# A decoder layer: experts in three phases, four steps ahead, and input projections in two halves

**Trace summary.** The page is one execution under the profiler, slowest core; times in us unless marked ns, Lnnn a source line. Parts: engine busy times, 40 slices in busy tenths (PEclk is TensorE's granted clock), DMA queues, the critical chain, the costliest instruction groups (busy, mean ns, idle before and its releaser), DMA issues.

```text
span 164.5 us, 3893 instructions
## 1 busy us (share of the span) xinstructions
PE 145.1 (88%) x1271; PEld 96.7 (59%) x1272; DVE 130.0 (79%) x373; ACT 108.9 (66%) x247; POOL 80.5 (49%) x130
## 2 busy tenths in 40 slices
PE   6995989888989999999999899977894999999940
PEld 5363677333432333334333599867893999899920
DVE  6598668999588878887969159898989558899972
ACT  3136777667676876868587998945672688688700
POOL 7067101125783546464547445878453356436521
PEclk9999999999999999999999999999999599999996
DMA  5960434950123332222222015000000440100001
GB/s 159 240 266 0 191 105 139 230 186 14 56 66 79 85 92 73 64 68 64 64 68 64 4 56 203 2 4 0 0 0 0 102 159 4 32 4 0 0 0 32
DMA packets 7188, 12.23 MB, mean 74 GB/s; under 512 B 809, under 2 KB 2946, under 8 KB 7170
## 3 DMA queue, kind: packets, MB, share of 16 engines
q1 hardware_dynamic: 7170, 12.00, 24.0%
HBM read 10.93 MB, written 1.06 MB: 73 GB/s over the span
## 4 chain that ended last, share of the span: by engine, by line
PE 44%; DVE 23%; issue 15%; POOL 7%; ACT 5%; DMA 3%; POOLq 1%; SPq 0%; DVEq 0%; ACTq 0%
PE bank L924 9%; PE bank L939 8%; PE bank L819 5%; DVE region_j L1139 5%; DVE h_parts L1270 4%; PE bank L801 3%; PE bank L807 3%; DMA row<-rows 3%; PE bank L781 3%; PE bank L663 2%; PE bank L683 2%; DVE region_m L1261 2%; PE bank L676 2%; DVE region_p L1036 2%; POOL h_parts L442 1%
## 5 line engine op out<-in xcount | busy, mean ns | idle before, releaser
L1139 DVE CUSTOM_DVE_ANT_0 region_j<-bank,mbias 128x512 bf16<-128x512 f32 x64 | 41.5, 688 | 10.1 <-PE bank L781 9.4
L573 ACT ACTIVATE region_p<-bank 128x512 f32<-128x512 f32 x64 | 34.8, 600 | 15.1 <-PE bank L807 14.8
L939 PE MATMUL bank<-h_parts,split 128*128 128x256 f32 x216 | 38.8, 290 | 1.0 <-POOL h_parts L442 0.9
L924 PE MATMUL bank<-x_parts,split 128*128 128x256 f32 x216 | 38.8, 292 | 0.0
L939 PEld LDWEIGHTS bank<-h_parts,split 128*128 128x128 f32 x216 | 31.9, 197 | 1.9 <-POOL h_parts L442 1.5
L924 PEld LDWEIGHTS bank<-x_parts,split 128*128 128x128 f32 x216 | 31.4, 196 | 1.1 <-issue 0.8
L397 POOL TENSOR_TENSOR split<-raw,split 128x512 fp32r<-128x512 f32 x18 | 23.2, 1290 | 2.7 <-ACT split L491 2.5
L617 ACT ACTIVATE region_p<-bank,col 128x256 f32<-128x256 f32 x36 | 16.7, 466 | 7.6 <-PE bank L924 7.4
L442 POOL TENSOR_TENSOR h_parts<-region_m,h_parts 128x256 fp32r<-128x256 f32 x18 | 14.1, 782 | 14.6 <-DVE h_parts L1270 14.6
L819 PE MATMUL bank<-region_p,vx 128*16 128x256 f32 x256 | 19.4, 384 | 0.4 <-ACT region_x L510 0.3
L405 POOL CAST qx<-rowmax 128x4 bf16<-128x4 f32 x16 | 3.3, 207 | 33.4 <-DVE rowmax L1139 33.4
(11 more groups left out here) (147 smaller groups left out, 238.7 us busy)
## 6 DMA issues: line engine op xcount, KB each, us to landing
raw<-w SPq DMA_DIRECT2D x18, 256.0 KB, 2.7
region_p<-weights SPq DMA_DIRECT2D x8, 256.0 KB, 3.9
heads<-region_p SPq DMA_DIRECT2D x1, 768.0 KB, 3.3
kx<-heads SPq DMA_DIRECT2D x12, 64.0 KB
region_p<-ctx_w SPq DMA_DIRECT2D x1, 640.0 KB, 6.3
kx<-heads SPq DMA_DIRECT2D x12, 48.0 KB
region_m<-mask SPq DMA_DIRECT2D x1, 512.0 KB, 7.6
region_x<-x_t_w SPq DMA_DIRECT2D x1, 320.0 KB, 3.0
```

The lines of the kernel that those rows point to most:

```text
L573: act.activation(pt[:, (2 * r + s) % (2 * GH), 512 * j:512 * j + 512], a_bank(("T", r, j, s))[:, :], ACT.Exp, scale=HEAD_SCALE).then_inc(a ...
L924: mm = pe.matmul(bank[u % 4][:, 0:S], lhs[2 * o][:, w], rhs[:, b, :], start=(k == 0), stop=(k == 2))
L939: mm = pe.matmul(down_bank(n)[:, 0:S], lhs[2 * o + 1][:, w], rhs[:, u % 4, :], start=(hc == 0 and k == 0), stop=(hc == HC - 1 and k == 2))
L1139: dve.tensor_tensor_reduce(junk[:, n % 4, :], v_bank(("S", r, q, s))[:, :], mbias[:, q, :], 1.0, LOWEST, ALU.add, ALU.max, rowmax[:, 2 * b ...
```

**Timings so far.**

| what | value |
|---|---|
| time, median of 3 runs | 166.97 us |
| the profiled execution's own time | 166.38 us |
| its span | 164.5 us |
| PE (matmul) busy | 145.1 us, 88% |
| DVE (VectorE) busy | 130.0 us, 79% |
| ACT (ScalarE) busy | 108.9 us, 66% |
| POOL (GpSimd) busy | 80.5 us, 49% |
| mean granted clock of TensorE | 0.981 |

**Reference program.**

```python
x = layernorm(x + self_attention(x))           # 16 heads, in_proj 128 -> 3*128, relative keys, out_w
x = layernorm(x + cross_attention(x, context)) # 16 heads, masked, wq wk wv wo
logits = x @ gate_w + gate_b
top_w, top_i = top_k(logits, 2)
combine = softmax(top_w) scattered to 8 experts
out = 0
for e in range(8):
    h = gelu(x @ w1[e] + b1[e])                # 128 -> 512
    out += combine[:, e] * (h @ w2[e] + b2[e]) # 512 -> 128
out += gelu(x @ ws1 + bs1) @ ws2 + bs2         # the shared expert
x = layernorm(x + out)
```

**Change tried.** Experts run in three phases: four with the first batch alone (two hidden chunks a step), five with both batches side by side (one chunk a step, 512 columns), and the first four with the second batch. The steps are 512 columns wide, 36 in all, TensorE is four steps ahead, and h_parts has three slots. VectorE makes every low part; GpSimd splits all weight chunks during the attention rounds (raw has three buffers instead of five). The second batch's chain is placed in the first steps. The second bias of the experts is added by a matmul into the last sum. The bias of the output projection is added to the residual by GpSimd. The input projections are done in two halves of 256 columns, and the bias row comes with the third load. Part of the filler matmuls is replaced by the projection of the context's values. The constant fill of kx is shared between VectorE and GpSimd. The last store is split over two queues.

```diff
-RAW = 5
+RAW = 3
-IN_STEPS = 15
-AHEAD = 6
-LAG = 4
+AHEAD = 4
+FIRST = 4
+SLOTS = 3
...
-        h_parts = sb("h_parts", [P, 2, 4, S], F32R)
+        h_parts = sb("h_parts", [P, 2, SLOTS, 2 * S], F32R)
...
+        groups = [(o, 0, 1) for o in range(FIRST)] + [(o, 0, 2) for o in range(FIRST, EX)] \
+            + [(o, 1, 1) for o in list(range(1, FIRST)) + [0]]
+        steps = [(g, hc) for g in range(len(groups)) for hc in range(0, HC, 3 - groups[g][2])]
+        last_step = {g: k for k, (g, hc) in enumerate(steps)}
+        TOTAL = len(steps)
+        SECOND = 2 * FIRST
+        THIRD = SECOND + HC * (EX - FIRST)
+        FINAL = len(groups) - 1
+
+        def by_vector(s):
+            return s % 4 == 0 if s < SECOND else s % HC == 0 if s < THIRD else s % 2 == 1
...
-            sp.dma_start(xw[:, 0:PROJ_W + P], x_t_w[:, 0:PROJ_W + P]).then_inc(in_xw, 16)
-            sp.dma_start(xw[:, PROJ_W + P:], x_t_w[:, PROJ_W + P:]).then_inc(in_x_rest, 16)
-            sp.dma_start(row[:, 0:ROW["out_b"][0]], rows[:, 0:ROW["out_b"][0]]).then_inc(in_bias, 16)
+            sp.dma_start(xw[:, 0:2 * P], x_t_w[:, 0:2 * P]).then_inc(in_xw, 16)
+            sp.dma_start(xw[:, PROJ_W:], x_t_w[:, PROJ_W:]).then_inc(in_x_rest, 16)
+            sp.dma_start(row[:, 0:ROW["out_b"][1]], rows[:, 0:ROW["out_b"][1]]).then_inc(in_bias, 16)
+            sp.dma_start(xw[:, 2 * P:PROJ_W], x_t_w[:, 2 * P:PROJ_W]).then_inc(in_wv, 16)
...
+            def project(t, half):
+                pe.matmul(bank[2 * half + t // QT][:, t % QT * S:(t % QT + 1) * S],
+                          xw[:, PROJ_W + t * P:PROJ_W + (t + 1) * P], xw[:, 2 * P * half:2 * P * (half + 1)],
+                          start=True, stop=True).then_inc(qkv_ready, 1)
...
+            def up(s):
+                g, hc = steps[s]
+                o, b, n = groups[g]
+                if s >= 4:
+                    pe.wait_ge(gelu_done, gelus(s - 4))
+                if s < THIRD:
                     pe.wait_ge(wl_ready, 2 * o + 1)
+                if s in (0, SECOND):
+                    pe.wait_ge(x2l_ready, s // SECOND + 1)
+
+                for i in range(3 - n):
+                    w = slice((hc + i) * P, (hc + i + 1) * P)
+                    cols = slice(i * n * S, (i + 1) * n * S)
+                    for k, (lhs, rhs) in enumerate(((w_high, x2h), (w_high, x2l), (w_low, x2h))):
+                        mm = pe.matmul(bank[s % 4][:, cols], lhs[2 * o][:, w],
+                                       rhs[:, b:b + n, :].rearrange("p b n -> p (b n)"), start=(k == 0), stop=(k == 2))
                 mm.then_inc(up_ready, 1)
...
+            between = {0: "wo1", 2: "x2_t1", 4: "gate1", SECOND + 2: "comb_t1", THIRD + 3: "fin0"}
+            for s in range(TOTAL):
+                if steps[s][0] == 2 and s == last_step[1] + 1:
+                    pe.wait_ge(comb0_free, 1)
+                down(s)
+                if s in between:
+                    turn_other(between[s])
+                if s + AHEAD < TOTAL:
+                    up(s + AHEAD)
+            turn_last()
...
+            key_bias(0)
+            take_projection(0)
+            dve.wait_ge(qkv_taken, B)
...
             self_products(0)
             self_scores(0)
+            key_bias(1)
+            take_projection(1)
             self_probs(0)
...
+            def hidden_low(s):
+
+                if s >= SLOTS:
+                    dve.wait_ge(down_done, s - SLOTS + 1)
+                if by_vector(s):
+                    dve.wait_ge(high_by_v, v_highs(s))
                 else:
...
+                    dve.wait_ge(high_by_a, s + 1 - v_highs(s))
+                dve.tensor_tensor(h_low[:, s % SLOTS, :], hs(s), h_high[:, s % SLOTS, :].bitcast(F32),
+                                  ALU.subtract).then_inc(low_ready, 1)
```

**Effect.** The edit saved 3.3% of the run time.

The changed kernel takes 160.34 us, the median of 4 runs (159.66 to 161.66), against 166.87 us before (median of 4, 166.13 to 167.16). The ratio on record is 0.967, with a 95% interval of 0.9615 to 0.9726: the gain is 5.5 us by that ratio and 6.5 us by the medians.

What follows compares the result with a forecast made beforehand. The prediction took TensorE as the limit of the expert stage, with VectorE becoming the second; 2.4 + 2.5 + 1 + 1 = 7 us gave about 160 us, a smaller clock dip perhaps another half: 159.5 us, range 155 to 163.5 us.

Steps and rivals of the forecast that it cites:

- Matmuls of 512 columns on TensorE: Expert stage: 240 matmuls of 256 columns become 120 of 512, 0.02 us saved for each pair, 2.4 us.
- The waits: Expert stage: TensorE's waits fall from some 7 us to about 4.5 us, 2.5 us gained.
- a second limit: Expert stage: VectorE, with some 54 us of work, has about as much as TensorE; slower case 170 us, chance 0.08.
- the second batch's chain, squeezed into the first steps: Expert stage: this chain, in eight steps of about 1.5 us, will stall TensorE there.
- The 36 low halves: Expert stage: VectorE makes all low halves, 512 wide, at 0.65 us for each of 36.
- all its other work: Expert stage: VectorE's highs, sums, router and norms, which with the low halves make some 54 us in all.
- the dip of the clock: Expert stage: a smaller dip of the granted clock may give another half us beyond the sum of 7 us.
- The start: Input projections in two halves: products start about 1.2 us sooner, of which about 1 us stays.
- The tail: After the experts: no weighting of the last expert, sums in two pieces, store on two queues, about 1 us gained.
- The attention rounds between: Between start and experts: they keep their work; three more weight chunks on GpSimd and ScalarE fit idle time.

**Why the prediction was right in its sum and wrong in its terms.**

The forecast was 159.5 us (155 to 163.5), the time 160.34 us. The forecast added 2.4 us for wider matmuls and 2.5 us for shorter waits in the expert stage, 1 us at the start and 1 us in the tail. In the two profiled executions the stage gained 7.9 us instead of 4.9, the start lost 2.7 us, the attention rounds lost 0.4 us and the tail gained nothing. None of the four terms came out as forecast; that the sum did, because errors of opposite sign met, is luck.

**The main cause.** The whole gain is made in the expert stage, from the first up matmul to the last down: 67.9 us before, 60.0 us after, and 60.0 to 60.2 us in three more traces with the same stage. With the old start put back and the new expert stage kept, the stage is 60.2 us and the kernel took 159.01 us, so nothing of the gain hangs on the start. Two parts of the change make it. Taking GpSimd out of the low halves is worth 2.5 to 2.9 us of the stage: in the kernel before with all low halves on VectorE the stage fell to 65.0 us and the time to 163.22 us, and in the changed kernel with every other low half back on GpSimd it rose to 62.5 us and 162.87 us. The rest of the change to this stage makes the other 5.0 to 5.4 us, as the same two runs show: the three phases with steps of 512 columns, and what came with them (four steps ahead, three slots, the second batch's chain in the first steps, weight chunks split earlier). Of that the width of the matmuls is worth 1.2 us; the other parts were not tried one by one.

**Matmuls of 512 columns on TensorE: right in kind, twice too large.** The forecast was 2.4 us: 0.02 us, an estimate that rested on no row, for each of 120 pairs of 256 columns that become one matmul of 512. Two lines of the changed kernel's chain (start us, us, what) give less:

```profile
136.89 0.68 PE bank L990 x3
...
142.50 0.72 PE bank L990 x6
```

Three matmuls of 512 columns take 0.68 us and six of 256 columns take 0.72 us, so a pair saves 0.013 us and 120 pairs 1.6 us. With the five experts' matmuls of the second phase made of 256 columns again, the stage grew by 1.2 us.

**The waits: the step that was too timid.** The forecast let about 7 us of waits, the clock's dip among them, fall to 4.5 us, a gain of 2.5 us. Of the 7.9 us of the stage the width has 1.2 us, so what the forecast counted as waits gave 6.7 us. It argued that VectorE, alone with the low halves, would be busy for some 54 us and become a second limit, and that the second batch's chain, squeezed into the first steps, would stall TensorE. VectorE was busy for 46.5 of 60.0 us. The 36 low halves were priced well (0.65 us each forecast, 0.69 us measured). The term that was too large is all its other work, the high halves, sums, router and norms: of the 54 us they are 30.6 us, and they took 21.9 us. In the kernel before they had taken 34.6 us, and with all low halves on VectorE there, and nothing else changed, 27.2 us: beside GpSimd's low halves VectorE's other operations had been taking longer than they need. Fewer and wider operations (11 high halves of 512 columns instead of 36 of 256, among others) make the way from there to 21.9 us. Four lines of the kernel before show the effect of GpSimd (timeline: start us, us, engine, line):

```profile
117.36 0.41 DVE L1253 TENSOR_TENSOR region_j<-bank,region_p 128x256 f32<-128x256 f32 x1
...
117.52 0.74 POOL L442 TENSOR_TENSOR h_parts<-region_m,h_parts 128x256 fp32r<-128x256 f32 x1 [0.23 <-DVE h_parts L1270]
...
117.70 0.84 DVE L1273 TENSOR_TENSOR h_parts<-region_m,h_parts 128x256 fp32r<-128x256 f32 x1
...
118.46 0.41 DVE L1261 TENSOR_TENSOR region_m<-region_j,region_m 128x256 f32<-128x256 f32 x1
```

The weighing (L1253) reads one operand from PSUM and takes 0.41 us. The low half (L1273) has the same 256 columns and both inputs in SBUF, and takes 0.84 us while GpSimd is at its own low half (L442). The sum (L1261), again with both inputs in SBUF, takes 0.41 us once GpSimd is done. Another sum of that form took 1.51 us, from 108.42 us, while GpSimd split a weight chunk (1.48 us, from 108.17 us). It ended 0.28 us after GpSimd did, and so did the low half above: here the loss went with what was left of GpSimd's instruction. The Trainium skill says in "GPSIMD Engine Reference", section "Specifications", that GpSimd's SBUF interfaces are shared with VectorE and contend with VectorE instructions in a two-port mode or with two SBUF inputs. The traces agree: with all low halves on VectorE they took 0.43 us, and the weighing of 256 columns took 0.41 to 0.42 us with GpSimd at work and without.

Nor did the second batch's chain, squeezed into the first steps, stall TensorE much. The waits that the profile names for the stage fell from 5.8 us to 2.3 us, and only 0.8 us of these fall in the first steps (the second batch's projection and the first batch's router weights). And with them went the dip of the clock, for which the forecast had allowed half a microsecond more: in the kernel before, the 1.8 us wait for the second batch's router weights is followed by a stretch of 10 us with a granted clock of 0.88 and one of 0.95, by an estimate from these two rows 1.7 us of full clock (10 x 0.12 + 10 x 0.05). In the kernel before with all low halves on VectorE the wait (2.2 us) and the dip (0.83) are still there; in the changed kernel, and in every run with its three phases, that wait is gone and the clock is 1.00 over the stage. How the some 4 us that the phases bring beside the width (5.0 to 5.4 us less 1.2) divide between these waits and the clock was not isolated by a run.

**The start: wrong in sign.** The forecast was that projections in two halves let the self-attention start sooner and keep about 1 us. The first half of that step held: its output was begun at 13.94 us instead of 14.94 us. The step that failed was to carry this forward to the first scores of the cross-attention. It followed VectorE, and did not look at what TensorE does between. In the kernel before TensorE projects the context's values and subtracts the key's parts (the key chain, which feeds the scores) while self-attention runs; the change moves the values behind the first scores and puts the transposes of the self-attention output in front of the key's parts in its program. TensorE then waits 2.07 us, the granted clock falls to 0.50 for some 6 us (15 to 21 us), and the key chain, now behind, runs late: the first scores came at 27.43 us instead of 24.75 us, and at 26.6 and 26.4 us in two other executions with the same start. With seven filler matmuls in the wait the clock stayed at 1.00 and they came at 24.55 us (the kernel took 159.92 us, which is not clearly less); with the key chain back ahead of the transposes they came at 24.45 us and the kernel took 158.63 us, which is 1.7 us (by the medians) to 2.5 us (by the ratios) less than the change as it was made. Even then the first up matmul came at 90.47 us, against 90.41 us before: the forecast gain of 1 us is not there with the order mended. The Trainium skill says in "TensorE: Matmul & The Clock Gate", section "What's actually happening", that the throttled state is the default and activity releases it; the clock, which stayed at 1.00 beside the fillers and fell to 0.50 without them, agrees.

**The tail: no gain.** The forecast was 1 us for a last expert without weighing, a sum in two pieces and a store over two queues. From the last down matmul to the end it is 6.18 us before and 6.14 us after. The last transposes start 1.23 us after that matmul, where it was 0.98 us: the weighing of 0.42 us is gone, but the bias matmul of 0.69 us now stands there. From these transposes to the end it is 4.9 us instead of 5.2 us. No run tried these parts one by one.

**The attention rounds between** lost 0.4 us, near the forecast of none. With the old start put back they are as long as before (65.7 us from the first scores to the first up matmul).

**What to carry to other kernels.**

Before an engine is called nearly full, look for the same operation with and without a busy neighbour in the timeline: VectorE took 0.84 us beside GpSimd for what took it 0.43 us alone, and giving it twice as many low halves raised its busy time by only 3.3 us and made the kernel 1.5% faster (ratio 0.985, interval 0.9721 to 0.998). When a step is made earlier on one engine, read the program order of the engine that takes its result: an early result behind which independent work now queues can come out late. A wait of TensorE costs more than its length where the granted clock falls behind it, as it did here, so independent work belongs into the wait: with the key chain moved there the kernel took 158.63 us instead of 160.34 us.

**What the runs showed of the hardware.**

The granted clock fell to 0.50 after single waits of 2.1, 1.9 and 3.0 us at the start (three traces), and stayed at 1.00 where the wait was 0.86 us or filled. After a wait of 1.77 us at the start of the kernel before it stayed at 1.00 too, but after one of 1.79 us in its expert stage it fell to 0.50, so these traces give no length of a wait from which it falls. Not every operation of VectorE suffers beside GpSimd's elementwise work: those with both inputs in SBUF (0.43 us alone, 0.84 us beside it) and the casts within SBUF do (256 columns 0.28 us alone, 0.83 us beside it), the weighing, which reads one operand from PSUM, does not (0.41 to 0.43 us over all 16 in the kernel before).
